# Another engine and another source for the low half of the turned x in a two-part attention kernel

**Trace summary.** One profiled execution on the slowest core, in us unless ns is written; L12 is line 12 of the kernel. 1 busy time (PEld: TensorE's weight loads), 2 busy tenths in 40 slices (PEclk: granted clock), 3 DMA queues, 4 the chain that ended last, 5 costly groups with the idle time before them and its releaser, 6 DMA issues. The chain is left out here.

```text
span 1742.9 us, 47413 instructions
## 1 busy us (share of the span) xinstructions
PE 1620.4 (93%) x14578; PEld 1370.9 (79%) x14578; DVE 1424.3 (82%) x4938; ACT 1197.1 (69%) x3427; POOL 941.8 (54%) x1256
## 2 busy tenths in 40 slices
PE   5999999999999999999999994699999999999997
PEld 4788888888888888888888873588788888888886
DVE  5888888888888888888888864778878888888884
ACT  3878777787787787787877872466566666666652
POOL 2767676777776676766767762323333334333322
PEclk9999999999999999999999997899999999999998
DMA  5233323333333333332232321000001000000000
GB/s 187 74 77 82 81 74 83 77 75 83 76 81 78 76 81 79 75 84 76 75 83 75 79 59 30 13 1 20 20 24 32 18 18 18 18 18 18 22 23 12
DMA packets 104503, 99.15 MB, mean 57 GB/s; under 512 B 20689, under 2 KB 70610, under 8 KB 104146
## 3 DMA queue, kind: packets, MB, share of 16 engines
q1 hardware_dynamic: 103536, 96.72, 21.6%
q10 hardware_dynamic: 866, 1.26, 0.2%
HBM read 22.41 MB, written 8.39 MB: 18 GB/s over the span
## 5 line engine op out<-in xcount | busy, mean ns | idle before, releaser
L370 ACT ACTIVATE probs<-scores,neg_max 128x256 f32<-128x256 f32 (+1 forms) x1024 | 423.2, 429 | 100.9 <-DVE neg_max L488 98.0
L477 DVE SCALAR_TENSOR_TENSOR turned_ab<-qk_p,bqk_sb,turn_sb 128x512 f32<-128x512 f32 x512 | 358.7, 742 | 13.5 <-PE qk_p L593 12.2
L294 POOL TENSOR_TENSOR qk<-turned_ab,swapped_b 128x512 f32<-128x512 f32 x256 | 328.9, 1285 | 65.7 <-DMA swapped_b<-turned_ab 52.9
L488 DVE CUSTOM_DVE_ANT_0 scores<-scores,mask_sb 128x256 f32<-128x256 f32 (+1 forms) x1024 | 327.3, 390 | 5.3 <-PE scores L630 5.3
L301 POOL TENSOR_TENSOR probs<-probs,inv 128x256 f32<-128x256 f32 x256 | 157.4, 615 | 269.1 <-DVE inv L496 268.9
L1218 PEld LDWEIGHTS down<-w_sb,mid 128*128 128x128 f32 x2048 | 247.1, 192 | 30.3 <-DVE acc L1065 14.4
L593 PE MATMUL qk_p<-x_hl,w_hl 128*128 128x256 f32 x1536 | 252.4, 301 | 15.8 <-DVE turned_ab L477 10.3
L1218 PE MATMUL down<-w_sb,mid 128*128 128x128 f32 x2048 | 253.0, 277 | 8.7 <-DVE acc L1065 6.1
L357 ACT ACTIVATE probs_T<-turned_p 128x768 f32<-128x768 f32 x256 | 208.2, 813 | 76.9 <-PE turned_p L641 72.3
L304 POOL TENSOR_SCALAR probs<-probs,inv 128x256 f32<-128x256 f32 x512 | 240.2, 483 | 0.0
L593 PEld LDWEIGHTS qk_p<-x_hl,w_hl 128*128 128x128 f32 x1536 | 200.8, 192 | 47.8 <-issue 23.3
(11 more groups left out here) (116 smaller groups left out, 2617.1 us busy)
## 6 DMA issues: line engine op xcount, KB each, us to landing
swapped_b<-turned_ab SPq DMA_DIRECT2D x1024, 64.0 KB, 2.0
x_in<-in_x SPq DMA_DIRECT2D x32, 128.0 KB, 2.2
x_res<-in_x SPq DMA_DIRECT2D x32, 128.0 KB, 2.3
x<-x_new SPq DMA_DIRECT2D x32, 128.0 KB, 1.9
xb<-x SPq DMA_DIRECT2D x16, 256.0 KB, 2.8
xr<-x SPq DMA_DIRECT2D x16, 256.0 KB, 3.0
out<-fin SPq DMA_DIRECT2D x64, 64.0 KB, 1.7
w_sb<-in_w SPq DMA_DIRECT2D x2, 1024.0 KB, 8.8
```

Source lines behind the costliest of these rows:

```text
L294: pool.tensor_tensor(qk[row.parity][:, side, 2 * j:2 * j + 2, :], turned_ab[n % 4][:, 0, :, :], swapped_b[n % 4][:, :, :], ALU.add).then_i ...
L370: last = act.activation(probs[u % 4][:, h, at:at + keys], scores[u % 2][:, h, at:at + keys], ACT.Exp, scale=-1.0, bias=neg_max[u % 4][:, t ...
L477: last = dve.scalar_tensor_tensor(out=turned_ab[n % 4][:, :, c, :], in0=part, scalar=bqk_sb[:, col:col + 1], in1=turn_sb[:, side, :, :], o ...
L488: last = dve.tensor_tensor_reduce(s, s, mask_sb[:, COLS - keys:COLS], -1.0, 3.0e38, ALU.add, ALU.min, neg_max[u % 4][:, t, h:h + 1])
```

**Starting point.**

- median of 3 runs: 1743.75 us (1740.67 to 1743.85)
- profiled execution: 1744.95 us, span 1742.9 us
- granted TensorE clock, mean: 0.985 of full speed
- TensorE matmul busy: 1620.4 us (93%)
- TensorE weight load busy: 1370.9 us (79%)
- VectorE busy: 1424.3 us (82%)
- ScalarE busy: 1197.1 us (69%)
- GpSimd busy: 941.8 us (54%)

**Reference program.**

```python
x = x + _layernorm(_L0_attn_ref(_layernorm(x), W_in, b_in, W_out, b_out))

def _L0_attn_ref(x, W_in, b_in, W_out, b_out):
    proj = x @ W_in.T + b_in                       # q, k, v: 3 x 16 heads x 64
    q, k, v = ...                                  # (b, head, t, 64)
    q, k = _rope(q, sin, cos), _rope(k, sin, cos)
    att = softmax(mask(q @ k.T / 8))
    y = att @ v
    return y @ W_out.T + b_out
```

**Modification.** ScalarE copies the bank twice: rounded into the high half, and in full into a new buffer x_T. The second copy waits for the low half of the row before, which reads that buffer, and its end releases the bank. GpSimd, no longer VectorE, forms the low half as x_T minus the high half, between a weighing and an addition of the rotated halves in sub-step 3. The projection of v0 waits for the high half ahead of its first two products and for the low half ahead of its third. The projections of v1, v2 and v3 wait for the high half alone, since v0 has waited for the low one.

```diff
+        x_T = sb("x_T", [D, COLS])
@@ wait_side_free, the bank after the job xT
-                    return wait(pe, x_lo, row.count(1, 1))
+                    return wait(pe, x_copied, row.count(1, 1))
@@ GpSimd
+            def low_half_x(row):
+
+                pool.wait_ge(x_hi, row.count(1, 1))
+                pool.wait_ge(x_copied, row.count(1, 1))
+                pool.tensor_tensor(x_hl[row.parity][:, LO, :], x_T[:, :], x_hl[row.parity][:, HI, :].bitcast(F32),
+                                   ALU.subtract).then_inc(x_lo, 1)
...
                             weigh(row, u)
+                        if s == 3 and ahead == 1 and (b + 2).exists():
+                            low_half_x(b + 2)
                         row, n = unit(b, 2 * s, back)
@@ ScalarE
                         act.activation(x_hl[new.parity][:, HI, :], side_p[:, 0:COLS], ACT.Copy).then_inc(x_hi, 1)
+                        wait(act, x_lo, new.count(1, 0))
+                        act.activation(x_T[:, :], side_p[:, 0:COLS], ACT.Copy).then_inc(x_copied, 1)
@@ VectorE
-            def low_half_x(row):
-                dve.wait_ge(x_hi, row.count(1, 1))
-                dve.tensor_tensor(x_hl[row.parity][:, LO, :], side_p[:, 0:COLS],
-                                  x_hl[row.parity][:, HI, :].bitcast(F32), ALU.subtract).then_inc(x_lo, 1)
...
-                    if s == 3 and new.exists():
-                        low_half_x(new)
@@ TensorE, side_job
-                    pe.wait_ge(x_lo, row.count(1, 1))
+                    pe.wait_ge(x_hi, row.count(1, 1))
                     half, t = divmod(int(job[1]), 2)
                     at = 2 * FEATS + 512 * half
                     for i, (of_w, of_x) in enumerate(TERMS):
+                        if job == "v0" and of_x == LO:
+                            pe.wait_ge(x_lo, row.count(1, 1))
```

More of the change, by code:

```diff
@@ L174, in attention_part @@
         x_hi = sem("x_hi")
+        x_copied = sem("x_copied")
         x_lo = sem("x_lo")
```

**After the run.** New time over old: 1.0087, so slower.

The changed kernel took 1757.56 us (median of 4 runs, 1756.93 to 1761.06) against 1743.8 us (4 runs, 1740.67 to 1744.1; one more run of it than in the table above) before: a ratio of 1.0087, 95% interval 1.0069 to 1.0105. It is slower by 13.8 us, where 7 us faster had been forecast. The profiled execution has a span of 1758.8 us; VectorE is busy 1410.5 us (1424.3 before), ScalarE 1203.5 us (1197.1), GpSimd 965.0 us (941.8), and the granted clock is the same 0.985.

What follows compares the result with a forecast made beforehand. The prediction took attention, about 1,050 of 1,743 us, as bound by TensorE, with little idle time. Additions absorbed, a likeliest gain of 0.22 us times 31 rows, about 7 us, gave 1737 us, range 1729 to 1743.

Steps and rivals of the forecast that it cites:

- TensorE stops waiting for the low half: In each row's attention, v0 no longer waits for VectorE's low half, about 0.42 us; TensorE starts v0 about 0.4 us earlier.
- only 0.1 to 0.4 us a row of this stays: Of v0's earlier start in each row, 0.1 to 0.4 us remains, likeliest 0.22; times 31 rows, about 7 us.
- ScalarE's chain through the copy of v0: ScalarE, nearly continuous, copies v0 right after its exponential; through it the next reciprocal and maxima gain only 0.1 to 0.2 us.
- TensorE's longest repeated one: In attention, v0's wait for the low half: 30 times, 12.7 us of matmul idle time and 18.8 us of weight-load idle time.
- ScalarE's second copy and GpSimd's subtraction are absorbed: The added 0.39 us ScalarE copy ahead of probs_T and about 0.61 us on GpSimd fit into slack, delaying nothing.
- the strongest way to the other side: Added copy delays probs_T, added waits cost TensorE and ScalarE issue time: 0.2 us a row beyond the gain, about 1750 us.

**Why the prediction was wrong.**

**The main cause.** The prediction said 7 us faster, and the kernel was 13.8 us slower, ratio 1.0087. The change moved ScalarE's hardware loop over pairs of rows by 6 instructions and made its body 3 longer. Five instruction packets then moved in each round at the same places of the body (1, 6, 65, 190 and 318 of 323, the last three 125 and 128 apart), the last 5 instructions before its end; in the kernel before there were none at fixed places. And ScalarE stood for about 2.2 us at every branch back to the loop's start. That the place of the loop is the cause was shown from both sides, with idle instructions (waits on a semaphore that is already signalled) put ahead of the loop. With 80 of them in the changed kernel, its body of 323 instructions untouched, the stall was gone and it took 1741.09 us; with 20 of them the stall stayed (1755.2 us, one run). With 12 of them in the kernel before, and nothing of the change in it, it took 1761.95 us for 1741.77 us, and the same stall stood in the trace.

The rounds of the loop show the sum (mean of 12, from branch to branch; "moved by" is the number of idle instructions ahead of the loop):

| kernel | us a round | issue wait of ScalarE, 200 to 900 us |
|---|---|---|
| before | 63.80 | none |
| before, moved by 12 | 65.43 | 24.1 us |
| before, moved by 80 | 63.78 | none |
| changed | 64.89 | 24.3 us |
| changed, moved by 20 | 64.88 | 24.4 us |
| changed, moved by 80 | 63.28 | none |

Over the 12 branches back the stall costs 12 x (64.89 - 63.28) = 19.3 us, and in the same rounds the change itself gives 12 x (63.78 - 63.28) = 6.0 us back. That makes 13.3 us of the 13.8 us. With 80 idle instructions ahead of the loop in both kernels, the changed one took 1741.09 us and the one before 1746.99 us: the change alone is worth 5.9 us, near the 7 us that were forecast, to within a few us.

**Step: TensorE stops waiting for the low half, so that the first value projection (v0) starts about 0.4 us earlier in each row.** Right, somewhat under-sized: in one row that was compared, v0 starts 3.76 us after the scores, for 4.34 us before, and TensorE's wait for the low half (30 times, 18.8 us of weight load and 12.7 us of matmul) is gone.

**Step: only 0.1 to 0.4 us a row of this stays, likeliest 0.22.** The size was right once the stall is out of the way: (63.78 - 63.28) / 2 = 0.25 us a row. The reason given was too narrow. It named ScalarE's chain through the copy of v0, which no run tested; the trace shows TensorE's next weight load (for q and k) waiting for VectorE's turned_ab as well. Between 200 and 900 us, about 22 rows, that wait grew from 8.5 us (22 times) in the kernel before to 15.5 us (44 times) in the changed kernel free of the stall. That is about 0.3 us a row, out of the 0.6 us that the load of v0 had waited:

```profile
PEld qk_p L593 <- DVE turned_ab L477: 8.5, 22, 0.4
```

```profile
PEld qk_p L600 <- DVE turned_ab L486: 15.5, 44, 0.7
```

The wait for the low half was also called TensorE's longest repeated one. Among the matmuls it was; among the weight loads this one was longer over the whole span, 21.2 us against 18.8 us:

```profile
PEld qk_p L593 <- DVE turned_ab L477: 21.2, 39, 1.8
```

**Step: ScalarE's second copy and GpSimd's subtraction are absorbed, so what is added costs nothing.** This is the step that failed. Where the added work stands it does cost nothing: the product that reads probs_T starts 1.50 us after the scores, before it was 1.51 us, and GpSimd's subtraction, 0.73 us and not the 0.61 us taken from a multiplication of its size, is done at 547.10 us, 1.3 us before v0 starts at 548.42 us. But the added ScalarE instructions also moved and lengthened its loop, a term that the sum put at nothing, and that cost 2.2 us of ScalarE in one piece at each branch back, 1.6 us of it in the length of the round: 19.3 us against a gain of 6.0 us.

**Step: the strongest way to the other side, a late probs_T and issue time of 0.2 us a row beyond the gain, about 1750 us.** It named ScalarE and issue time, and the kernel did get slower, but not in this way. Probs_T was not late by the copy, and no small cost of each added instruction is seen; the wait comes once a pair of rows, and it came as well in the kernel before when only idle instructions were put ahead of its loop. No row of the kernel before shows such a wait: its body ended about 7 instructions short of the next place at which a packet moves, an estimate from the places with 12 idle instructions ahead of the loop (12 less the 5 by which the body of 320 then passed the last packet, at 315). What could have been asked is whether an engine that runs a hardware loop gets more or moved instructions: ScalarE, GpSimd, TensorE and SyncE loop over pairs of rows, VectorE does not.

Two of the five packets move about 1 and 6 instructions after ScalarE's branch, round after round, and only in the three kernels with the 2.2 us wait (changed; changed, moved by 20; before, moved by 12). At the branch at 487.07 us the first of the two starts at 488.05 us, within the wait (487.60 to 489.76 us), and the second at 490.24 us, after it. That packets and wait come and go together is measured; that the wait is for a packet is the author's reading.

**Left open.** The places are read from the times at which packets move, within some instructions, and not from addresses. Why a body that reaches a few instructions over one such place more stalls at its branch was not shown, and whether longer bodies always stall was not tried. Nor was a version that keeps the 5.9 us and pays neither the stall nor the 5 us of the 80 idle instructions at the start.

**What to carry to other kernels.**

When a change adds or moves instructions on an engine that runs a hardware loop, their cost may be more than their duration, as here, where two copies of 0.40 us in a pair of rows came with 2.2 us at each branch back: look in the new trace for a wait for "issue" at the first instruction of the loop's body, once a round (here 26.4 us in 12 pieces), and at the instruction packets on the page (here 120 for 60), before the change's own idea is blamed. Idle instructions ahead of the loop can show whether place is the cause, but one number of them that changes nothing proves nothing: here 20 left the stall and 80 removed it. Put some ahead of the old kernel's loop too. Compare the two kernels with the same number, since instructions ahead of the first work had a price of their own here (5.2 us for 80). An idea can be right in size and sign (here 0.25 us a row) and be buried under a loss three times as large (19.3 us against 6.0 us) that has nothing to do with it.

**What the runs showed of the hardware that was not expected.**

- 12 idle instructions ahead of ScalarE's loop made the kernel 20.2 us slower (1761.95 us for 1741.77 us); 80 of them cost 5.2 us, about 5.0 us of it at the start (first bank copy at 12.8 us, not 7.8 us).
- With the stall, ScalarE stands for 2.2 us at a branch back (24.3 us in 11 pieces), of which 1.6 us a round reach the end; about five more packets of 8,192 bytes move in each round. A body of 323 instructions had this stall at two places (not moved, moved by 20) and none at a third (moved by 80), a body of 320 had none at two places (not moved, moved by 80) and the stall at a third (moved by 12).
- On GpSimd the subtraction of 128x256 with a rounded (fp32r) operand and output took 0.73 us, where a multiplication of 128x256 in place took 0.61 us. The rounded type does not seem to be the reason: at 128x512 an fp32r subtraction took 1.27 us and an fp32 addition 1.29 us.
